# A feature-interaction tower: the second half of a weight matrix is loaded after twelve gathers, and gathered rows are split ahead of its last banks

## What was changed

The first two pieces of w1 (banks 0 to 4) are asked for as before, and the small bias loads follow them. The other two (banks 5 to 9) are asked for when twelve of the fifteen gathers have landed. ScalarE rounds the gathered rows right behind the first two pieces; the third piece is rounded between the first copy of transposed embeddings and the copy of the left factor, the fourth after the last of these copies. VectorE makes the remainders of banks 0 to 2, then those of all gathered rows, then banks 3 and 4. GpSimd makes the remainders of banks 5 to 9, once VectorE has copied two parts of the transposed embeddings, and none of the rows. TensorE runs six matmuls on zeros behind remainders of w1 in place of fourteen.

```diff
--- before.py
+++ after.py
@@ -91,7 +91,11 @@
 
 MAX_AB = 5
 
-NBANK_DVE = 8
+NBANK_DVE = 5
+
+NBANK_LO_EARLY = 3
+
+W1_FIRST = 2
 
 
 def act_banks(g):
@@ -322,7 +326,6 @@
         gathered = [sem(f"gathered{k}") for k in range(2)]
         eye_rounded = sem("eye_rounded")
         emb_hi_made = sem("emb_hi_made")
-        emb_last_lo_made = sem("emb_last_lo_made")
         emb_lo_made = sem("emb_lo_made")
         sel_made = sem("sel_made")
         x0_turned = sem("x0_turned")
@@ -382,11 +385,19 @@
             sp.dma_start(w0a_sb[:, :, :], a["w0a"]).then_inc(w0_loaded, 16)
             sp.wait_ge(tab_b_loaded, 16)
             sp.dma_start(w0b_sb[:, :, :], a["w0b"]).then_inc(w0_loaded, 16)
-            for k, (n0, n1) in enumerate(W1_PIECES):
-                cols = slice(n0 * N, min(n1 * N, F * H))
+
+            def load_w1(k):
+                cols = slice(W1_PIECES[k][0] * N, min(W1_PIECES[k][1] * N, F * H))
                 sp.dma_start(w1_sb[:, cols], a["w1"][:, cols]).then_inc(w1_loaded[k], 16)
+
+            for k in range(W1_FIRST):
+                load_w1(k)
             sp.dma_start(bias[:, 0:3 + C1 + C2], a["bias"]).then_inc(bias_loaded, 16)
             sp.dma_start(b1_rows[:, :], bass.AP(a["b1"].tensor, 0, [[0, 128], [1, H]])).then_inc(bias_loaded, 16)
+
+            sp.wait_ge(gathered[0], 16 * (LAST_GATHERS - NS))
+            for k in range(W1_FIRST, len(W1_PIECES)):
+                load_w1(k)
 
             sp.wait_ge(x1_hi_made, 1)
             for dst, src in ((wt1_sb[:, :, :], a["wt1"]), (wt1d_sb[:, :], a["wt1d"]), (dense_sb[:, :], a["dense"]),
@@ -432,12 +443,8 @@
                 ).then_inc(gathered[n >= LAST_GATHERS], 16)
 
 
-            pool.wait_ge(emb_hi_made, 3)
-            pool.wait_ge(gathered[1], 16 * (F - LAST_GATHERS))
-            nc.gpsimd.tensor_tensor(emb_x[:, F + LAST_GATHERS:, :], emb[:, LAST_GATHERS:F, :], emb_x[:, LAST_GATHERS:F, :].bitcast(fp32),
-                                    ALU.subtract).then_inc(emb_last_lo_made, 1)
-
-            pool.wait_ge(emb_lo_made, 2)
+
+            pool.wait_ge(upper_ds_kept, 2)
             for n in range(NBANK_DVE, NBANK):
                 cols = slice(n * N, min(n * N + N, F * H))
                 pool.wait_ge(w1_hi_made, n + 1)
@@ -524,10 +531,8 @@
 
             make_w1_hi(0)
             make_w1_hi(1)
-            make_w1_hi(2)
             make_emb_hi(NS, LAST_GATHERS, 0)
             make_emb_hi(LAST_GATHERS, F, 1)
-            make_w1_hi(3)
 
             def keep_left(q):
 
@@ -551,9 +556,11 @@
 
             act.wait_ge(x0_turned, TURN // 2)
             keep_lower_ds(0)
+            make_w1_hi(2)
             keep_left(0)
             keep_lower_ds(1)
             keep_lower_ds(2)
+            make_w1_hi(3)
 
             def keep_x1_hi(q):
                 act.wait_ge(products_used, NT0 * (q + 1))
@@ -692,10 +699,12 @@
                 nc.vector.tensor_tensor(emb_x[:, F + f0:F + f1, :], emb[:, f0:f1, :], emb_x[:, f0:f1, :].bitcast(fp32), ALU.subtract).then_inc(emb_lo_made, 1)
 
             make_emb_lo(0, NS, 1)
-            for n in range(NBANK_DVE - 1):
+            for n in range(NBANK_LO_EARLY):
                 make_w1_lo(n)
             make_emb_lo(NS, LAST_GATHERS, 2)
-            make_w1_lo(NBANK_DVE - 1)
+            make_emb_lo(LAST_GATHERS, F, 3)
+            for n in range(NBANK_LO_EARLY, NBANK_DVE):
+                make_w1_lo(n)
 
             dve.wait_ge(bias_loaded, 32)
             nc.vector.tensor_scalar(bias[:, 3 + C1 + C2:4 + C1 + C2], bias[:, 2:3], float(D), None, ALU.mult).then_inc(bias_scaled, 1)
@@ -851,16 +860,16 @@
                 warm(1, g_ps)
             pe.wait_ge(w0_folded, 1)
             warm(3, g_ps)
-            for k in range(1, NBANK_DVE):
+            for k in range(1, NBANK_LO_EARLY + 1):
                 pe.wait_ge(w1_lo_made, k)
                 warm(2, g_ps)
 
             pe.wait_ge(eye_rounded, 1)
-            pe.wait_ge(emb_lo_made, 2)
+            pe.wait_ge(emb_hi_made, 2)
             warm(2, g_ps)
             pe.wait_ge(emb_hi_made, 3)
             warm(1, g_ps)
-            pe.wait_ge(emb_last_lo_made, 1)
+            pe.wait_ge(emb_lo_made, 3)
             for d in range(D):
                 end = mm(y_ps[0:RX, d // DY, (d % DY) * BT:(d % DY + 1) * BT], emb_x[:, :, d], eye_r[:, :], start=True, stop=True)
                 if d % DY == DY - 1:
```

## What the kernel has to compute

```python
def _cin_layer(X0, Xi, W, b):
    H = W.shape[0]
    F0_, Fi = (X0.shape[1], Xi.shape[1])
    Wr = W.reshape(H, F0_, Fi)
    return jnp.einsum('hjk,bjd,bkd->bhd', Wr, X0, Xi) + b[None, :, None]
...
X0 = embedded_features            # (1024, 39, 16), gathered from 39 tables
for W, b in ((W0, b0), (W1, b1), (W2, b2)):      # 128 outputs each
    Xi = _cin_layer(X0, Xi, W, b)
    res.append(Xi.sum(axis=2))
z = jnp.concatenate(res, axis=1)
...
h = jnp.concatenate([z, dense_ctx], axis=1)
h = jnp.maximum(h @ W_top1 + b_top1, 0.0)
h = jnp.maximum(h @ W_top2 + b_top2, 0.0)
return h @ W_top3
```

## Where the time went without the edit

| what | us |
|---|---|
| median of 3 runs | 202.23 (201.02 to 202.92) |
| profiled execution, its time | 201.27 |
| span of its slowest core | 199.5 |
| spans of the 8 cores | 198.0 to 199.5 |

### Its profile

One profiled execution on the slowest core, in us unless ns is written; L12 is line 12 of the kernel. 1 busy time (PEld: TensorE's weight loads), 2 busy tenths in 40 slices (PEclk: granted clock), 3 DMA queues, 4 the chain that ended last, 5 costly groups with the idle time before them and its releaser, 6 DMA issues.

```text
span 199.5 us, 3110 instructions; the slowest of 8 cores (198.0 to 199.5 us)
## 1 busy us (share of the span) xinstructions
PE 189.3 (95%) x909; PEld 150.1 (75%) x909; DVE 145.8 (73%) x438; ACT 111.4 (56%) x360; POOL 138.0 (69%) x145
## 2 busy tenths in 40 slices
PE   7778699999999999999999999999999999998995
PEld 6668598665677776787777777777777888886994
DVE  4469557656888979689787867999999989785001
ACT  4421564543666766787576667737465585783011
POOL 4778450143877898989999999999877888983000
PEclk9996889999999999999999999999999999999999
DMA  4969900552336564330002221000000000000000
GB/s 57 293 160 250 307 10 2 148 186 82 106 101 208 183 201 115 100 96 0 2 15 74 74 59 36 2 3 0 0 0 2 2 5 0 0 0 0 3 0 0
DMA packets 6915, 14.36 MB, mean 72 GB/s; under 512 B 1918, under 2 KB 3234, under 8 KB 6898
## 3 DMA queue, kind: packets, MB, share of 16 engines
q1 hardware_dynamic: 6274, 13.77, 23.5%
q0 software_dynamic: 480, 0.12, 0.7%
q10 hardware_dynamic: 144, 0.26, 0.4%
HBM read 9.54 MB, written 0.00 MB: 48 GB/s over the span
## 4 chain that ended last, share of the span: by engine, by line
PE 83%; DMA 9%; DVE 4%; ACT 2%; SPq 1%; issue 1%; DVEq 0%
PE y_ps L926 18%; PE y_ps L918 18%; PE y_ps L923 18%; PE x_ps L892 11%; DMA g_sb<-in_w 5%; DMA w_sb<-in_tables 5%; PE y_ps L1033 4%; PE g_ps L935 4%; PE g_ps L804 3%; DVE acc L776 2%; PE g_ps L873 1%; PE y_ps L865 1%; PE g_ps L1046 1%; ACT scaled L572 1%; PE g_ps L883 1%
## 5 line engine op out<-in xcount | busy, mean ns | idle before, releaser
L572 ACT ACTIVATE scaled<-y_ps,x_t 128x128 f32<-128x128 f32 x292 | 83.3, 368 | 51.0 <-PE y_ps L926 47.7
L776 DVE SCALAR_TENSOR_TENSOR acc<-y_ps,x_t,acc 128x128 f32<-128x128 f32 x300 | 84.1, 342 | 13.1 <-PE y_ps L926 12.0
L468 POOL TENSOR_TENSOR scaled<-scaled 128x512 f32<-128x512 f32 x57 | 76.6, 1343 | 23.1 <-ACT scaled L572 18.4
L918 PE MATMUL y_ps<-w_hi,x_hi 128*128 128x512 f32 (+1 forms) x160 | 73.6, 460 | 0.4 <-ACT x_hi L562 0.4
L926 PE MATMUL y_ps<-w_hi,x_lo 128*128 128x512 f32 (+1 forms) x160 | 62.5, 390 | 0.1
L923 PE MATMUL y_ps<-w_lo,x_hi 128*128 128x512 f32 (+1 forms) x160 | 62.3, 390 | 0.0
L918 PEld LDWEIGHTS y_ps<-w_hi,x_hi 128*128 128x128 f32 x160 | 30.1, 188 | 12.6 <-issue 4.4
L923 PEld LDWEIGHTS y_ps<-w_lo,x_hi 128*128 128x128 f32 x160 | 30.2, 189 | 10.8 <-issue 4.1
L926 PEld LDWEIGHTS y_ps<-w_hi,x_lo 128*128 128x128 f32 x160 | 30.1, 188 | 7.0 <-DVE x_lo L729 0.5
L892 PE MATMUL x_ps<-products,w_sb 117*128 117x512 f32 (+2 forms) x70 | 29.3, 510 | 0.0
L717 DVE TENSOR_TENSOR products<-l_left,products 117x512 f32<-117x512 f32 (+1 forms) x21 | 23.9, 1136 | 0.0
(11 more groups left out here) (110 smaller groups left out, 158.1 us busy)
## 6 DMA issues: line engine op xcount, KB each, us to landing
products<-l_left SPq DMA_DIRECT2D x42, 78.0 KB
w_sb<-in_w SPq DMA_DIRECT2D x3, 832.0 KB, 4.6
g_sb<-in_w SPq DMA_DIRECT2D x2, 768.0 KB, 10.9
products<-l_left SPq DMA_DIRECT2D x21, 58.5 KB
wt_sb<-in_wt SPq DMA_DIRECT2D x1, 768.0 KB, 5.9
w_sb<-in_tables SPq DMA_DIRECT2D x1, 640.0 KB, 9.0
w_sb<-in_tables SPq DMA_DIRECT2D x1, 512.0 KB, 7.7
g_sb<-in_w SPq DMA_DIRECT2D x1, 512.0 KB, 11.3
```

The source lines that it names most:

```text
L468: nc.gpsimd.tensor_tensor(total, total, scaled[:, k, n, :], ALU.add).then_inc(pool_step, 1)
L572: end = nc.scalar.activation(scaled[:, g % 2, i, m * H:(m + 1) * H], y_ps[:, (NBANK * g + n) % YRING, m * H:(m + 1) * H], ACT.Copy, scale= ...
L776: nc.vector.scalar_tensor_tensor(into, y, x, into, ALU.mult, ALU.add).then_inc(stepped, 1)
L918: mm(out, hi, w1_hi[:, cols], start=True, stop=False)
```

## Forecast, written ahead of the run

From 20 to 32 us a chain through several engines was taken to bound the kernel, with ScalarE late for the gathered rows; the left factor's earlier copy made 202.2 minus about 0.8, so 201.4 us, between 199.8 and 203.2.

## On the chip

Slower: a run takes 2.8% more time than it did.

The changed kernel takes 207.6 us (206.95 to 208.88) against 202.23 us: 1.0282 times as long, 95% interval 1.0196 to 1.0369. In the profiled execution (207.42 us) the spans of the cores, 198.0 to 199.5 us before, lie between 198.7 and 205.6 us.

The account below looks back on a forecast made before the run.

Parts of the forecast that it names:

- The last gather lands 3.9 us after its issue, so the transposes start 1.6 us earlier.: Ahead of the transposes: gather issued at 21.68 us, landed at 25.6; transposes start near 26.5 in place of 28.1 us.
- the sum: Whole kernel: 202.2 us minus about 0.8 from the earlier copy of the left factor gives 201.4 us.
- the way to a slower kernel: Twelfth gather at 24 us, left factor waiting until 31.7, 2.37 us of transposes doubled at halved clock: about 204.5 us.
- The copy of the left factor waits for the third piece and runs at about 30.5 us.: Behind the first transposed part: piece lands near 28.8, rounded by about 30.5; copy 0.7 us earlier than 31.24 us.
- GpSimd's remainders of five banks of w1 cost nothing.: GpSimd's five banks, about 6 us, end near 36.5 us; TensorE wants the first only after 41 us: no cost.
- The start of the transposes moves the end by as much.: From layer 1 to the end: layer 1 runs as before, so an earlier start moves the end equally, about 0.8 us.
- The bound itself: From 20 to 32 us: ScalarE reaches the gathered rows at 26.52 us, behind the third piece's 1.67 us of rounding.

## Looking back

### Why the prediction was wrong

The main cause: with fewer matmuls on zeros and the last gathered rows coming later, TensorE sits idle ahead of the transposes, and the clock that it is then granted is 0.50 of full speed for up to almost 14 us, while it works without a pause in the steps that lead into layer 1. On the slowest core it was idle for 4.03 us; the granted clock was 0.51 from 30 to 36 us and 0.50 from 36 to 42 us, where the same core had 1.00 before. The core's span grew by 6.8 us: 2.1 from the later start of the transposes (the turning of the gathered rows, which all later work needs), 4.7 at half clock behind it. The kernel is timed by its slowest core, so one core with a long dip is enough.

Runs that bear it out: the kernel before, with nothing changed but six matmuls on zeros in place of fourteen, took 205.7 us against 201.9; on a core of it whose transposes even started 0.4 us earlier, 176.0 us followed them in place of 171.4. The changed kernel with the wait filled to its end by 26 more matmuls took 204.6 us in place of 207.6, with a clock of 1.00 on every core and the loads as late as ever. With the loads of w1 all asked for early again and eight matmuls in the wait it took 201.7 us, level with before (0.999, interval 0.996 to 1.002). A fill of sixteen with the late loads did not help the time (208.1 us): on the slowest core it ended 1.75 us too early, and the half clock came back there.

Point by point:

- *The last gather lands 3.9 us after its issue, so the transposes start 1.6 us earlier.* Wrong. The shortest landing time of the kernel before was taken for one that now had 1.2 MB asked for at the same moment: 768 and 448 KB at 22.19 us, the last gather at 22.31 us. It landed after 6.64 us, and the transposes came 2.1 us later instead. Where the instruction that issues the gather was over before the load was asked for (begun at 20.65 us and 0.94 us long, against 21.91, on core 4), its rows were being rounded at 22.96 us, 2.3 us after the issue. A start only 0.58 us ahead did not do: on core 5 the instruction began at 21.51 us and took 1.40 us, the load was asked for at 22.09, and the rows were rounded at 28.85. With the second half of w1 held back until every gather had landed, the last rows were rounded within 3 us of the issue on all cores. The Trainium skill, "DMA: Bandwidth & Descriptors", section "Issuing engines are not separate DMA queues", says that transfers started by different engines run on the same 16 DMA engines and interleave; the 6.64 us behind a load that another engine had started agree with it.
- *The matmuls on zeros were left out of the sum*, except as the way to a slower kernel. This is the step that failed most: they were priced at nothing, without a reason, and with them gone the clock cost 4.7 us on the slowest core. With the loads early again and the wait left unfilled, the kernel was still 1.6% slower than before. The way to a slower kernel named the right mechanism, but sized it at the transposes only (2.4 us more) and gave a kernel slower by over 1% a chance of 0.14. By the traces the half clock runs on far beyond the transposes: 2.7 us of the loss lie between them and layer 1 and 2.0 us behind its start. The Trainium skill, "TensorE: Matmul & The Clock Gate", Part 1, says that a monitor sets the clock by how busy TensorE has lately been; the clock that falls behind an idle stretch, 1.00 to 0.51 here, agrees with it. That the clock then stayed at 0.50 while the rows show the engine busy for 6.00 of 6.00 us does not, and there the measurement decides.
- *The copy of the left factor waits for the third piece and runs at about 30.5 us.* (The sum took 0.8 us off for this step, where its own figures give 0.7.) The third piece landed 5.4 us after it was asked for (5.9 had been assumed) and did not hold the slowest core, where the copy ran at 33.06 us, 0.38 us after ScalarE was free, behind TensorE. It did hold a core whose last rows came early: core 4's TensorE waited 0.85 us for the copy, and behind that wait its clock stayed at half for about 10 us. With the load held back until every gather had landed it became the bound, 2.64 us of waiting.
- *GpSimd's remainders of five banks of w1 cost nothing.* No cost is seen: they ended near 38.7 us on the slowest core (near 36.5 was expected), and with early loads and a filled wait the slowest core took 171.3 us from the transposes to the end, against 171.4 us on the same core before.
- *The start of the transposes moves the end by as much.* Wrong wherever the clock was halved past the start of layer 1 (2.0 us on the slowest core); right on core 2 (164.3 us from layer 1 to the end, 164.4 on core 3 before).
- The bound itself was read from one core. On the slowest core of before ScalarE was late for the gathered rows; on six others it was waiting for the last gather, by 0.20 to 1.73 us; the longest was on core 4:

```profile
26.27 0.24 ACT L523 ACTIVATE emb_x<-emb 128x48 fp32r<-128x48 f32 x1 [1.73 <-DMA emb<-in_tbl,ids_sb]
```

Such a core had nothing to win from the third piece of w1 being out of ScalarE's way. The run with early loads and eight matmuls in the wait shows no gain, but its own matmuls held the transposes on seven of eight cores, so what the new order is worth without them is not shown.

Left open: how the loss of 2.8% divides exactly. With w1 asked for early but the wait not filled it was 1.6%, with w1 late and the wait filled also 1.6%, of which part is the fill's own; the two feed each other, since a later gather makes a longer wait. Why one core's clock comes back after some 3 us and another's after almost 14 is not settled by these runs, nor how long a wait has to be: 0.85 us on core 4 of the changed kernel was followed by half clock, 1.18 us on core 6 of the run with sixteen more matmuls was not.

### What to carry to other kernels

In this kernel the matmuls that filled a wait held up the clock of the work behind it: before such matmuls are cut, or a wait that they cover is made longer, find which work follows and what it takes at half the clock. A small transfer that others wait for should be out before a large one is asked for, not beside it; here the gather landed within 3 us of its issue on every core only when the large load waited for the landing, and then the load came late. Look at what is asked for in the same microsecond, and take its landing time from a row with that neighbour. And read the bound on all cores when the slowest one counts: what holds one of them is often not what holds the rest.

### What the runs showed of the hardware that was not expected

The clock stayed halved long after TensorE was busy again: on the slowest core after the change it worked 6.00 of 6.00 us from 30 to 36 us at 0.51 and again from 36 to 42 us at 0.50. A short wait was enough for it: 1.75 us on the slowest core of the run with sixteen more matmuls on zeros was followed by 0.50 to about 46 us. It also varied much between cores of one execution with the same program: over 34 to 40 us the granted clock was 0.50 on cores 0 and 3, 0.61 on core 4, 0.68 on core 5 and 1.00 on the other four, and the spans ran from 198.7 to 205.6 us.
